# Routed feed-forward after a time mix: another order in the front, and the last two blocks kept on chip

## The edit

In the front, GpSimd's queue takes the router's load from ScalarE's; the key products and their copies come after the first transposes; `through_time(1)` comes after `through_mix(2)`, `through_mix(3)` before `through_time(2)`; the exponentials and norms of sequence 0 come after the scaling of sequence 2, `exps` comes ahead of `normed` for sequences 1 and 2, and sequence 2's first half is normed ahead of the first block; a sequence's gates run after three steps of the early table, where they ran together with its later steps. There are 14 warming products instead of 11, and 12 more behind the ranks of sequence 2. VectorE's copies of first weights run up to two at a time ahead. At the end, blocks 37 and 38 are no longer scattered: the last tile's places in DRAM are cleared early, the last two tiles are loaded once block 36 is back, and four products with 0/1 matrices (`sel`, compared from the addresses) bring those blocks' rows of the last tile, which VectorE adds with their gates. The pads, their number and their place in the queue stay. Unchanged parts of the diff and declarations of tiles and semaphores are left out.

```diff
-PIECES = ((0, 4), (4, 8), (8, 12), (12, 14), (14, 15), (15, 16))
+PIECES = ((0, 4), (4, 8), (8, 12), (12, 14), (14, 16))
-DONE_AT = tuple(FIRSTS[2] + E if end <= 8 else blocks_before(end) for _, end in PIECES)
+LAST_TILE = TILES - 1
+SENT = blocks_before(LAST_TILE)
+KEPT = tuple(range(SENT, BLOCKS))
+DONE_AT = tuple(SENT if end == TILES else FIRSTS[2] + E if end <= 8 else blocks_before(end) for _, end in PIECES)
+ROOTED = ((12, 14), (14, 15), (15, 16))
+STORED = PIECES[:EARLY_PIECES] + ROOTED
-WARMING = 11
+WARMING = 14
+WARMING_LAST = 12
-NORMED_AT = ((2, 1, 0), (3, 0, 5), (3, 1, 6))
+NORMED_AT = ((2, 1, 0), (3, 0, 4), (3, 1, 5))
...
+            sp.dma_start(returned[K * P * LAST_TILE:K * TOKENS, :].rearrange("(p k) d -> p k d", k=K),
+                         pads[:, 0:K, 0:D]).then_inc(cleared, 16)
...
+            pool.dma_start(router[:], router_in).then_inc(router_loaded, 16)
             pool.memset(delta[:], 0.0).then_inc(zeroed, 1)
...
-            for i in range(BLOCKS):
+            pool.wait_ge(cleared, 16)
+            for i in range(SENT):
                 wait_y(pool, i)
...
-            act.wait_ge(mix_mm, 1)
-            act.activation(mixt[:], mixt_ps, ACT.Copy, scale=scalars[:, 0:1]).then_inc(mix_out, 1)
-            act.wait_ge(mix_mm, 2)
-            act.activation(wide[:, E:WD], mix_ps, ACT.Copy, scale=scalars[:, 0:1]).then_inc(mix_out, 1)
...
             turned(0)
+            act.wait_ge(mix_mm, 1)
+            act.activation(mixt[:], mixt_ps, ACT.Copy, scale=scalars[:, 0:1]).then_inc(mix_out, 1)
+            act.wait_ge(mix_mm, 2)
+            act.activation(wide[:, E:WD], mix_ps, ACT.Copy, scale=scalars[:, 0:1]).then_inc(mix_out, 1)
             scaled(0)
             turned(1)
             scaled(1)
             turned(2)
+            scaled(2)
+            turned(3)
             exps(0)
             normed(0, 0)
             normed(0, 1)
-            scaled(2)
-            turned(3)
             scaled(3)
+            exps(1)
             normed(1, 0)
-            exps(1)
             normed(1, 1)
...
+            exps(2)
+            normed(2, 0)
             rows_out(0)
-            normed(2, 0)
-            exps(2)
             rows_out(1)
...
             turn_tokens(0)
+            # the key products mixt_ps, mix_ps and centred_ps, moved here from ahead of ident_done
...
             turn_tokens(2)
-            through_time(1)
             through_mix(2)
             turn_tokens(3)
+            through_time(1)
             pe.wait_ge(consts, 3)
             ranks(0)
+            through_mix(3)
             through_time(2)
-            through_mix(3)
             ranks(1)
             through_time(3)
             pe.wait_ge(xt_out, SEQS)
             warm_up(WARMING_AGAIN, xt_ps[:, 0, 0:P])
             ranks(2)
+            warm_up(WARMING_LAST, xt_ps[:, 0, 0:P])
...
+            pe.wait_ge(sel_done, len(KEPT))
+            for n, i in enumerate(KEPT):
+                wait_y(pe, i)
+                for k in range(K):
+                    mm = pe.matmul(sel_ps[k], sel[n][:, k, :], y[i][:], start=n == 0, stop=n == len(KEPT) - 1)
+            mm.then_inc(sel_mm, 1)
...
+                less_top(s)
                 run(one_over_std(s - 1), find_slots(s))
                 if s < GATED_SEQS:
                     run(exponents(s))
                     table = early_table(s - 1)
-                    for _ in range(5):
+                    for _ in range(3):
                         next(table)
-                    run(gates(s), table)
+                    run(gates(s))
+                    run(table)
...
+            for n, i in enumerate(KEPT):
+                dve.wait_ge(xg_loaded[i], 16)
+                dve.tensor_tensor(out=sel[n][:], in0=last_addr[:], op=ALU.is_equal,
+                                  in1=xg[i][:, ADDR:ADDR + 1].bitcast(I32).unsqueeze(2).broadcast_to([P, K, P])) \
+                    .then_inc(sel_done, 1)
...
+            def last_together():
+
+                c = CHUNKS - 1
+                dve.wait_ge(sel_mm, 1)
+                dve.wait_ge(last_sent, 1)
+                dve.scalar_tensor_tensor(out=yk[:, LAST_TILE, D:2 * D], in0=sel_ps[0],
+                                         scalar=einv[:, SEQS - 1, c:c + 1], in1=ff[:, LAST_TILE, :],
+                                         op0=ALU.mult, op1=ALU.add).then_inc(last_sent, 1)
+                dve.wait_ge(last_sent, 2)
+                dve.scalar_tensor_tensor(out=ff[:, LAST_TILE, :], in0=sel_ps[1], scalar=gate1[:, c:c + 1],
+                                         in1=yk[:, LAST_TILE, D:2 * D], op0=ALU.mult, op1=ALU.add) \
+                    .then_inc(ff_done, 1)
...
-            put_together(3)
-            put_together(4)
+            gated_together(3)
+            spread_back(12, 14)
+            gated_together(4)
+            spread_back(14, 15)
+            last_together()
+            spread_back(15, 16)
             finish(3)
             finish(4)
-            put_together(5)
             finish(5)
```

More of the change, by code:

```diff
@@ L53 @@
 READY_STEPS = (full_blocks(6), FIRSTS[1], FIRSTS[2], BLOCKS)
-PIECES = ((0, 4), (4, 8), (8, 12), (12, 14), (14, 15), (15, 16))
+PIECES = ((0, 4), (4, 8), (8, 12), (12, 14), (14, 16))
 EARLY_PIECES = 3
 EARLY_TILES = PIECES[EARLY_PIECES - 1][1]
-DONE_AT = tuple(FIRSTS[2] + E if end <= 8 else blocks_before(end) for _, end in PIECES)
+LAST_TILE = TILES - 1
+SENT = blocks_before(LAST_TILE)
+KEPT = tuple(range(SENT, BLOCKS))
+DONE_AT = tuple(SENT if end == TILES else FIRSTS[2] + E if end <= 8 else blocks_before(end) for _, end in PIECES)
 BACK = tuple(sorted(set(DONE_AT)))
-assert DONE_AT[-1] == BLOCKS and blocks_before(12) >= FIRSTS[2] + E
+ROOTED = ((12, 14), (14, 15), (15, 16))
+STORED = PIECES[:EARLY_PIECES] + ROOTED
+assert blocks_before(12) >= FIRSTS[2] + E and len(KEPT) == 2
 EVICT_ACT = tuple(range(0, 9)) + tuple(range(30, BLOCKS))
@@ L119, in build @@
         step_no = sb("step_no", [P, MOST])
+        last_addr = sb("last_addr", [P, K, P])
+        sel = [sb(f"sel{i}", [P, K, P]) for i in range(len(KEPT))]
         pads = sb("pads", [P, E + SPARE, ROW])
@@ L234, in build @@
         total_ps = rank_bank[:, 0, CHUNKS * E:2 * CHUNKS * E].rearrange("p (u e) -> p u e", e=E)
+        sel_ps = (ret_ps[1][:, 1, 0:P], rank_bank[:, 0, 0:P])
         xgt_ps = (xt_ps[:, 0, :], u_ps[:, 0, :])
@@ L302, in build @@
         y_by_dve = sem("y_by_dve")
+        cleared = sem("cleared")
+        sel_done = sem("sel_done")
+        sel_mm = sem("sel_mm")
         y_sent = [sem(f"y_sent{i}") for i in range(len(BACK))]
@@ L306, in build @@
         yk_gated = sem("yk_gated")
+        last_sent = sem("last_sent")
         ff_done = sem("ff_done")
@@ L400, in _ @@
                 sp.dma_start(yk[:, first:end, :], back[:, first:end, :]).then_inc(yk_loaded[i], 16)
-            for i, (first, end) in list(enumerate(PIECES))[EARLY_PIECES:]:
+            for i, (first, end) in list(enumerate(STORED))[EARLY_PIECES:]:
                 sp.wait_ge(out_done, i + 1)
@@ L404, in _ @@
                 sp.dma_start(out_tiles[s][:, c:c + end - first, :], done[:, first:end, :]).then_inc(stored, 16)
-            sp.wait_ge(stored, 16 * len(PIECES))
+            sp.wait_ge(stored, 16 * len(STORED))
         @block.gpsimd
         def _(pool):
+            pool.dma_start(router[:], router_in).then_inc(router_loaded, 16)
             pool.memset(delta[:], 0.0).then_inc(zeroed, 1)
@@ L425, in _ @@
             pool.memset(pads[:], 0.0).then_inc(pads_ready, 1)
+            pool.iota(last_addr[:], pattern=[[1, K], [K, P]], base=K * P * LAST_TILE, channel_multiplier=0,
+                      allow_small_or_imprecise_dtypes=True).then_inc(consts, 1)
             pool.iota(step_no[:], pattern=[[1, MOST]], base=0, channel_multiplier=0,
@@ L470, in _ @@
             one_over_std(1, CHUNKS, 2 * CHUNKS)
-            pool.wait_ge(consts, 7)
+            pool.wait_ge(consts, 8)
             def dispatch(t, k):
@@ L498, in _ @@
                     in_=y[i][:], in_offset=None).then_inc(y_sent[[i < b for b in BACK].index(True)], 16)
-            for first, end in PIECES[EARLY_PIECES:]:
+            for first, end in ROOTED:
                 one_over_std(3, first, end)
@@ L504, in _ @@
         def _(act):
-            act.dma_start(router[:], router_in).then_inc(router_loaded, 16)
             for k in range(2):
@@ L626, in _ @@
             warm_up(WARMING, ret_ps[0][:, 0, 0:P])
[L627 to L633, removed]
             def turn_tokens(s):
@@ L684, in _ @@
             turn_tokens(0)
+            pe.wait_ge(keys_loaded, 32)
+            pe.wait_ge(h0c_done, 1)
+            pe.matmul(mixt_ps, hankel[:, 1, :], h0c[:], start=True, stop=True).then_inc(mix_mm, 1)
+            pe.matmul(mix_ps, h0c[:], hankel[:, 1, :], start=True, stop=True).then_inc(mix_mm, 1)
+            pe.wait_ge(router_loaded, 16)
+            pe.wait_ge(cmat_done, 1)
+            pe.matmul(centred_ps, cmat[:], router[:], start=True, stop=True).then_inc(centred_mm, 1)
```

(45 more changed lines are left out.)

## The computation

```python
x = L0_attn_x                                    # (4, 512, 128)
# n = layernorm(x); bound = circular conv(n, bind_key); hologram[t] = sum over s<=t of d**(t-s) bound[s]
# retrieved = circular corr(hologram, unbind_key); attn(n) = n + gate * retrieved
x = x + _layernorm(_L0_attn_ref(_layernorm(x), ...))
# per token: probs = softmax(xt @ router_w); top 2 of 8
# out = sum over the two of prob * (gelu(xt @ w1[e]) @ w2[e]),  w1 (8, 128, 512), w2 (8, 512, 128)
x = x + _layernorm(_L0_ffn_ref(_layernorm(x), router_w, w1, w2))
```

## The kernel as it stood

| | before |
|---|---|
| time, median of three runs | 157.63 us (156.81 to 158.37) |
| profiled execution: time, span | 156.23 us, 154.4 us |
| TensorE matmul, busy share of the span | 75% |
| VectorE | 59% |
| GpSimd | 55% |
| ScalarE | 48% |
| chain that ended last | PE 32%, DVE 18%, DMA 15%, issue 10%, SPq 10%, POOL 8% |
| indirect transfers to the list (L476) | 32, mean 978 ns each |
| indirect transfers of results (L495) | 39, mean 968 ns each |

### Its profile

The page is one execution under the profiler, slowest core; times in us unless marked ns, Lnnn a source line. Parts: engine busy times, 40 slices in busy tenths (PEclk is TensorE's granted clock), DMA queues, the critical chain, the costliest instruction groups (busy, mean ns, idle before and its releaser), DMA issues.

```text
span 154.4 us, 3643 instructions
## 1 busy us (share of the span) xinstructions
PE 116.4 (75%) x925; PEld 114.1 (74%) x925; DVE 90.4 (59%) x445; ACT 74.4 (48%) x192; POOL 85.3 (55%) x118
## 2 busy tenths in 40 slices
PE   7378986498970399999999249999999999980000
PEld 7377985497970299999999249999999999970000
DVE  1469368967899486559444302344444459899930
ACT  3032272915777395688546203666666466653000
POOL 7435434577277437737777777765555555552410
PEclk9956999659997558999999955999999999997555
DMA  2999930011111424114443334343336415139220
GB/s 45 258 371 401 370 76 0 0 52 52 41 37 54 103 70 103 55 34 99 115 125 103 90 97 109 105 107 103 86 92 176 164 38 170 34 104 259 54 63 0
DMA packets 19027, 17.04 MB, mean 110 GB/s; under 512 B 2512, under 2 KB 15824, under 8 KB 19008
## 3 DMA queue, kind: packets, MB, share of 16 engines
q1 hardware_dynamic: 14720, 11.20, 25.4%
q0 software_dynamic: 2272, 4.69, 9.2%
q10 hardware_dynamic: 2016, 0.92, 2.3%
HBM read 10.07 MB, written 6.73 MB: 109 GB/s over the span
## 4 chain that ended last, share of the span: by engine, by line
PE 32%; DVE 18%; DMA 15%; issue 10%; SPq 10%; POOL 8%; ACT 2%; ACTq 1%; POOLq 0%; DVEq 0%
PE ret_ps L746 10%; POOL slots_dram L476 6%; PE u_ps L734 5%; PE ret_ps L734 5%; PE ret_ps L665 4%; DMA hankel<-keys_dram 4%; DMA slots_dram<-rows,slot_of 3%; SPq L363 3%; DVE yk L1197 3%; DMA xg<-slots_dram 3%; DMA yk<-returned_dram 3%; SPq L367 2%; SPq L364 2%; PE ret_ps L663 2%; SPq L368 2%
## 5 line engine op out<-in xcount | busy, mean ns | idle before, releaser
L495 POOL DMA_INDIRECT returned_dram<-y,xg x39 | 37.8, 968 | 23.8 <-DVE y L1136 11.1
L746 PE MATMUL ret_ps<-w,hid_t 128*128 x312 | 42.9, 283 | 0.0
L476 POOL DMA_INDIRECT slots_dram<-rows,slot_of x32 | 31.3, 978 | 18.7 <-issue 7.9
L746 PEld LDWEIGHTS ret_ps<-w,hid_t 128*128 128x128 f32 x312 | 39.7, 199 | 0.1
L734 PE MATMUL u_ps<-xg_t,w_now 128*128 128x128 f32 x160 | 22.9, 290 | 0.0
L734 PE MATMUL ret_ps<-xg_t,w_now 128*128 128x128 f32 x152 | 21.7, 290 | 0.0
L734 PEld LDWEIGHTS u_ps<-xg_t,w_now 128*128 128x128 f32 x160 | 21.2, 206 | 0.0
L1109 DVE COPY w_now<-w 128x512 f32 x30 | 13.1, 435 | 13.5 <-issue 12.3
L1136 DVE TENSOR_SCALAR y<-ret_ps,xg 128x128 f32<-128x128 f32 x21 | 7.4, 351 | 22.0 <-PE ret_ps L746 21.9
L734 PEld LDWEIGHTS ret_ps<-xg_t,w_now 128*128 128x128 f32 x152 | 20.2, 206 | 0.0
L587 ACT ACTIVATE hid_t<-u_ps 128x512 f32<-128x512 f32 x20 | 11.9, 596 | 10.5 <-PE u_ps L734 10.0
(11 more groups left out here) (168 smaller groups left out, 184.0 us busy)
## 6 DMA issues: line engine op xcount, KB each, us to landing
xg<-slots_dram SPq DMA_DIRECT2D x39, 65.0 KB, 1.9
w<-w_dram SPq DMA_DIRECT2D x1, 2048.0 KB, 11.1
yk<-returned_dram SPq DMA_DIRECT2D x3, 512.0 KB, 4.3
x<-x_dram SPq DMA_DIRECT2D x4, 256.0 KB, 6.0
out_dram<-x ACTq DMA_DIRECT2D x3, 256.0 KB, 3.0
returned_dram<-y,xg POOLq DMA_INDIRECT x39, 3.0
slots_dram<-pads SPq DMA_DIRECT2D x8, 65.0 KB
slots_dram<-rows,slot_of POOLq DMA_INDIRECT x32, 2.3
```

The costliest lines, as they stand in the source:

```text
L476: pool.indirect_dma_start(out=slots, out_offset=bass.IndirectOffsetOnAxis(ap=slot_of[:, t, k:k + 1], axis=0), in_=rows[:, t, k, :], in_off ...
L495: pool.indirect_dma_start(out=returned, out_offset=bass.IndirectOffsetOnAxis(ap=xg[i][:, ADDR:ADDR + 1].bitcast(I32), axis=0), in_=y[i][:] ...
L746: mm = pe.matmul(y_ps[i % 2][:, 0:D], hid_t[i % 2][:, c, :], w2[:, bass.ds(e, 1), c, :].rearrange("p a f -> p (a f)"), start=c == 0, stop= ...
```

## Expected

The prediction took the relay of GpSimd's scatters, SyncE's loads and TensorE's products as the bound. Gains of 5.2 (scatters), 0.7 (clock) and 0.4 us (end) sum to 6.3, giving 151.3 us, range 148.6 to 154.4.

## Timing with the edit

The changed kernel takes 147.3 us (median of four runs, 146.56 to 148.14) against 157.22 us before (four runs, 155.16 to 158.37). The prediction was 151.3 us, at least 148.6. The profiled execution has a span of 144.9 us, 9.5 us less.

What follows compares the result with a forecast made beforehand.

Steps and rivals of the forecast that it cites:

- first scatter: GpSimd's first scatter: about 0.5 us later, as sequence 1's retrieval moves behind sequence 2's mix and the exponentials wait for ScalarE.
- holes in the row of scatters, to sequence 2's: GpSimd's waits for gates ahead of sequence 2's scatters: 6.4 us before, some 0.7 us left, a forecast gain of 5.7.
- from there to block 17: SyncE's loads and pads behind the scatters: order and length kept, so block 17 comes the same 5.2 us earlier.
- clock behind block 17, to block 30: TensorE behind its wait for block 17: a shorter wait may return 0.7 of roughly 2.3 us lost.
- the end: VectorE's tail from 135.7 us: removes 0.95 us before the last norm, adds a 0.35 us operation and waits; gains 0.4 us.
- Where the kernel is bound: The relay where the front acts: GpSimd scatters rows 1.26 us apart, SyncE queues blocks and pads, TensorE multiplies.
- The two holes: GpSimd's gate waits: 2.61 us ahead of the second sequence (VectorE awaiting a retrieval), 3.8 ahead of the third (ScalarE's late norms).
- The strongest way to be slower: Delayed exponentials and retrieval push the first scatter by 3 us, holes only move: 159.5 us; slower at all given 0.04.

## Review

### Why the prediction was right in its direction and wrong in its size

The main cause: GpSimd scatters rows in a row of transfers 1.26 us apart, and what follows waits for the scatters of sequence 2, through SyncE's queue and block 17. They started at 49.62 us instead of 56.14. Three things make up these 6.5 us. The new start brought VectorE's first residual (its add for sequence 0, ahead of all scatters) 3.3 us forward. Moving the retrieval of sequence 1 and the exponentials of sequence 0 back then cost 2.15 us ahead of the first scatter. The new orders, above all that of the gates, shortened the way from the first scatter to sequence 2's by 5.35 us. With the new front under the old end the kernel took 149.05 us, 0.9528 of the kernel before (0.9407 to 0.9649); the rest of the gain to 147.3 us is the new end.

In the spans of the two traces, the terms of the prediction and what they measured:

| term, us gained | forecast | measured |
|---|---|---|
| first scatter | -0.5 | 1.2 |
| holes in the row of scatters, to sequence 2's | 5.7 | 5.35 |
| from there to block 17 | 0 | 0.25 |
| clock behind block 17, to block 30 | 0.7 | 1.0 |
| from there to the third piece's add | 0 | 0.3 |
| the end | 0.4 | 1.4 |
| sum | 6.3 | 9.5 |

**Where the kernel is bound: right.** The prediction named the relay from GpSimd's scatters over SyncE's loads and pads to block 17, and said that a shift of the scatters passes through it whole. The lead was 6.5 us at sequence 2's first scatter and 6.8 at block 17 (90.93 and 84.16 us). That it did not shrink is luck: the eight pads ahead of block 17 landed 2.04 us after the last was issued instead of 2.85, and over eight traces this varied from 1.59 to 3.01 us.

**The step that failed: the price of the first scatter.** The prediction gave the first scatter 0.5 us of delay. It put the new start (the key products behind the first transposes, the longer warming) at nothing, and the moved retrieval and exponentials at 0.5 us. The first scatter came 1.2 us earlier, because the start was worth 3.3 us and the delay was 2.15.

The start before waits for the keys, runs its first products at a mean granted clock of 0.63 of full between 6 and 12 us, and has its first transposes behind the key products, at 9.55 us. The new one has its transposes at 6.85 us, right behind the warming products, and a clock of 1.00 there. VectorE reached its first residual at 17.63 us instead of 20.95; with the old start put back alone it was 20.54 us, with a clock of 0.62. With the orders of retrievals and gates both put back under the new start, the scatters of sequence 2 began at 50.91 us, 5.2 us ahead of the kernel before, and the kernel took 148.78 us. The price of the start could have been read from the same trace, where the chain of waits runs through the keys' transfer, landed at 7.3 us, and the products behind it, and where eight products of the first mix take 2.13 us that took 1.14 later. The Trainium skill (TensorE: Matmul & The Clock Gate, Part 1) says that the array's clock is halved by default and that activity releases it; the trace agrees as to activity, with 0.50 from 8 to 14 us behind a pause of 3.0 us in the kernel before, and 1.00 behind products that ran on to 0.3 us ahead of the transposes in the changed one. No row here shows the default: the clock reads 1.00 from the first warming product on.

The keys still time the new start. In the five traces that have it the first residual lies 11.2 to 11.3 us behind VectorE's first use of the keys (6.10 to 6.40 us), and it waits 1.6 to 2.0 us for GpSimd's roots; with the old start it was 13.6 us behind them in two traces (keys at 6.92 and 7.33 us) and 16.0 in a third. So some 1.0 of the 3.3 us is the earlier use of the keys, and 2.4 the shorter way behind them. Which of the three edits of the start (the router's load moved off the queue that loads the keys, the key products moved, 14 warming products) brings how much was not separated.

The delay: from the first residual to the first scatter it takes 8.8 us in the four traces with the old order of retrievals and mixes, and 9.6 to 11.0 us in the four with the new one. So the order costs 0.8 to 2.2 us there and not 0.5. The changed kernel's 11.0 us is the longest: its clock fell to 0.72 of full between 18 and 24 us, where the other three held 1.00.

**The two holes: the size was near, half the reason was not.** GpSimd's waits for gates fell from 6.4 to 1.2 us, by 5.2 us where 5.7 had been forecast. The hole ahead of sequence 2 did close by the gates' order: with that order alone put back it was 4.04 us again, and sequence 2 started 2.25 us later. The hole ahead of sequence 1 closed by the new order of retrievals and mixes, but no gain of that order is shown: with it alone put back the first hole was 1.73 us, the first scatter came at 26.18 us instead of 28.62, sequence 2's at 49.30, and the kernel took 146.24 us, not more than the changed one. Moving the retrieval of sequence 1 back delays the gates of sequence 0 by about what it saves later.

**Whether the parts add up: open.** The old start put back raised the time by 0.8 us, both old orders by 1.5, but with old start and old orders (the kernel before with the new end alone) it was 156.28 us, 9.0 more; its fastest run, 153.21 us, is 5.9 more. At sequence 2's scatters the old start costs 2.1 us under the new order and 5.2 under the old. Of this difference 0.9 us is the changed kernel's longer way from the first residual to the first scatter, in the run whose clock fell. Another 1.6 us lies between the first scatter and sequence 2's (26.35 us in the kernel before, 24.75 with both old orders under the new start). Only the two traces of the old front show it, and their mean granted clock is the lowest (0.86 and 0.85, against 0.91 to 0.93 in the other six), so it may be the clock's. The kernel before also lacks parts that were never put back by themselves: the 12 late warming products, the other places of the last norms, VectorE's copies of first weights further ahead, and `less_top`, which stands in the diff as an unchanged line but is new (the first step of the exponents, taken ahead of the slots). How much of the 9.0 us is a late start of the old front (its first residual lies at 20.95 us in one trace and at 24.63 in another) was not separated.

**The clock behind block 17: the size was near, the reason is not shown.** The prediction expected that a wait shortened to about 2 us would return 0.7 of the 2.3 us that TensorE loses behind it. TensorE waited 2.9 us there instead of 4.9, and from block 17's first transpose to block 30's result it gained 1.0 us. But the loss does not follow the wait: behind 3.5 us the products lost nothing in one run (the order of retrievals put back) and 2.3 us in another (the new front with the old end), and behind 4.2 us 1.6 (the gates' order put back).

**The end: right in kind, too small.** The prediction said that VectorE's own work sets the end, so that keeping two blocks on chip saves no transfer that ends last, only a wait of 0.95 us for the last root, less one operation: 0.4 us. With the end alone changed, VectorE's stretch from the third piece's add to the last add shrank from 17.8 to 16.8 us, in the changed kernel to 17.0, and the span behind the last add from 5.4 to 4.8 or 4.9 us: together 1.4 to 1.6 us. The wait is gone, and the new operations (two, of 0.33 and 0.35 us) cost nothing in sum: from the first gating of the last tiles to the last add it takes 6.4 us now and took 7.4 before, 0.95 of it the wait. That the span behind the last add got shorter belongs to the new end, since it is 5.4 to 5.5 us with the old end and 4.8 to 4.9 in every kernel with the new one. In all eight traces the span ends 6.0 to 6.3 us behind GpSimd's last root, and the new end has that root 0.5 us further ahead of the last add; that GpSimd sets the end of the span is not shown.

**The strongest way to be slower did not occur.** The first scatter was to slip by 3 us; it moved by 1.2 us the other way.

### What to carry to other kernels

In a relay of engines, ask what sets the first hand-over before pricing the holes behind it: here the start was worth 3.3 us and had been put at nothing, and a part that closes a hole by delaying the first hand-over may give back what it gains. Price moved products at the clock they will be granted: right behind the warming products the first mix took 1.20 us and a later one 1.14, where behind a pause of 3.0 us it had taken 2.13. Before adding up the parts of a change, look whether two of them act on the same wait.

### What the runs showed that was not expected

- The full clock survived a wait of over 3 us in one run (the order of retrievals and mixes put back: block 17's first eight products in 0.9 us) and fell behind 2.9 us in another (the changed kernel: 1.71 us). One such fall costs 1.5 us here and 2.6 us in the kernel before, counted from block 17's first transpose to block 30's result beside the run that kept the clock. The Trainium skill (TensorE: Matmul & The Clock Gate, Part 1) says of the rise to the full clock at a kernel's start that it varies from run to run of one kernel; here it is the fall that varies.
- The same eight pads were landed 1.59 to 3.01 us after the last was issued, from run to run, on the path to block 17.
- The old start lies at different places: the keys' first use at 7.33, 6.92 and 8.62 us in three traces, and at 6.10 to 6.40 in the five with the new start. The kernel before spread over 153.6 to 161.0 us in all its runs, the changed one over 146.6 to 148.1 in four.
